# A scatter by one-hot matrices, from fp32 products with gated one-hots to one fp32r product over high and low halves

**Profiler page.** How to read it: one execution, slowest core, us unless ns; L and a number is a source line. 1 busy time by engine, 2 the same in 40 slices (tenths; PEclk the granted TensorE clock), 3 DMA queues, 4 the chain that set the end, 5 groups by cost and what they waited for, 6 DMA issues and landing times.

```text
span 1707.0 us, 41081 instructions
## 1 busy us (share of the span) xinstructions
PE 1537.3 (90%) x9745; PEld 1279.9 (75%) x9745; DVE 1369.6 (80%) x5491; ACT 928.7 (54%) x2498; POOL 1163.8 (68%) x2066
## 2 busy tenths in 40 slices
PE   5999999999899989999999888888149999999997
PEld 4999999999788865555555567777138888888886
DVE  4999999999799959999999979999955656666552
ACT  1655655656577746667666667777024333433331
POOL 2777677676588846777777777776025777777777
PEclk8999999999999979999999999999559999999999
DMA  3211011010000000000000000000011111111100
GB/s 88 90 30 31 28 30 31 27 32 23 1 1 0 0 1 1 0 0 0 0 0 0 0 2 0 0 0 0 2 63 53 56 55 56 54 57 55 55 28 26
DMA packets 58428, 41.69 MB, mean 24 GB/s; under 512 B 3938, under 2 KB 57867, under 8 KB 58380
## 3 DMA queue, kind: packets, MB, share of 16 engines
q1 hardware_dynamic: 57304, 40.76, 7.6%
q10 hardware_dynamic: 1076, 0.37, 0.1%
HBM read 32.90 MB, written 8.22 MB: 24 GB/s over the span
## 4 chain that ended last, share of the span: by engine, by line
PE 66%; DVE 18%; issue 6%; ACT 4%; POOL 3%; DVEq 1%; DMA 1%; ACTq 0%; POOLq 0%; SPq 0%
PE bank L674 7%; PE bank L642 7%; PE bank L934 6%; PE bank L900 6%; PE bank L908 5%; PE bank L775 4%; PE bank L922 4%; PE bank L660 3%; PE bank L664 3%; PE bank L684 3%; PE bank L727 3%; ACT narrow L1064 3%; PE bank L782 2%; DVE wvo L1466 2%; DVE wide L1249 2%
## 5 line engine op out<-in xcount | busy, mean ns | idle before, releaser
L579 POOL TENSOR_SCALAR wide<-tokenrow,narrow 128x248 f32<-128x248 f32 x256 | 312.9, 1235 | 10.7 <-POOL narrow L576 9.1
L1140 ACT ACTIVATE narrow<-bank,cols 128x244 f32<-128x244 f32 x256 | 104.8, 460 | 249.2 <-PE bank L900 249.2
L1064 ACT ACTIVATE narrow<-bank,narrow 124x128 f32<-124x128 f32 x512 | 146.2, 374 | 110.3 <-PE bank L782 110.3
L1643 DVE TENSOR_SCALAR wide<-bank,cols 128x244 f32<-128x244 f32 x128 | 60.6, 473 | 163.3 <-PE bank L908 162.0
L775 PE MATMUL bank<-wx,narrow 128*124 128x512 f32 x256 | 127.9, 622 | 26.8 <-DVE wvo L1466 26.8
L674 PEld LDWEIGHTS bank<-wide 128*124 128x124 f32 x1024 | 123.1, 189 | 34.1 <-issue 29.3
L509 POOL TENSOR_TENSOR wide<-wide,narrow 124x512 f32<-124x512 f32 x128 | 130.4, 1040 | 9.2 <-DVE narrow L1291 9.2
L934 PEld LDWEIGHTS bank<-narrow,wide 128*124 128x124 f32 x1024 | 123.0, 189 | 8.6 <-DVE narrow L1626 3.8
L934 PE MATMUL bank<-narrow,wide 128*124 128x128 f32 x1024 | 124.2, 275 | 5.6 <-POOL wide L579 4.0
L674 PE MATMUL bank<-wide 128*124 128x128 f32 x1024 | 124.3, 275 | 4.3 <-ACT wide L977 4.3
L642 PE MATMUL bank<-wide 128*124 128x128 f32 x1024 | 124.0, 275 | 4.6 <-DVE wx L1226 4.6
(11 more groups left out here) (234 smaller groups left out, 4484.6 us busy)
## 6 DMA issues: line engine op xcount, KB each, us to landing
narrow<-idxrows SPq DMA_DIRECT2D x64, 236.4 KB
wide<-in_x_dram SPq DMA_DIRECT2D x64, 64.0 KB
wide<-in_x_dram SPq DMA_DIRECT2D x64, 62.0 KB
out_dram<-h SPq DMA_DIRECT2D x64, 62.0 KB
wide<-in_x_dram SPq DMA_DIRECT2D x64, 61.5 KB
out_dram<-h SPq DMA_DIRECT2D x64, 61.5 KB
w<-in_L_ffn_W_dram SPq DMA_DIRECT2D x1, 1024.0 KB
wide<-in_L_ffn_beta_w_dram SPq DMA_DIRECT2D x1, 512.0 KB
```

The costliest lines, as they stand in the source:

```text
L579: nc.gpsimd.tensor_scalar(E_PT[(r - 8) % 2][:, k, :], tokenrow[:, :], col[:, 0, k:k + 1], col[:, 1, k:k + 1], ALU.is_equal, ALU.mult).then ...
L1064: last = fn(C_t[:, c, e, :], bank[4 + 2 * c][0:P, e * D:(e + 1) * D], ACT.Copy, scale=C_c[s][:, c, E // 2 + e:E // 2 + e + 1])
L1140: fn(E_hm[k][:, f, :], bank[3 + k][:, f * Q4 * K:(f + 1) * Q4 * K], ACT.Gelu, bias=b1col[:, e0 + k, f:f + 1], scale=1.0).then_inc(e_hm, 1)
```

**Old kernel.**

| What | Before |
|---|---|
| Time, median of 3 runs | 1709.03 us (1705.9 to 1709.13) |
| The profiled execution's own time | 1708.81 us |
| Its span in the trace | 1707.0 us |
| TensorE (PE) busy | 1537.3 us, 90% of the span |
| VectorE (DVE) busy | 1369.6 us, 80% |
| GpSimd (POOL) busy | 1163.8 us, 68% |
| ScalarE (ACT) busy | 928.7 us, 54% |
| Mean granted clock of TensorE | 0.965 of full speed |

**Computes.**

```python
def _L1_ffn_ref(x, Wg, W1, b1, W2, b2):
    S = softmax(x @ Wg, axis=-1)
    G, I = top_k(swapaxes(S, 1, 2), k)
    ex = take_along_axis(x[:, None], I[..., None], axis=2)
    hmid = gelu(einsum('bekh,ehf->bekf', ex, W1) + b1)
    out = einsum('bekf,efh->bekh', hmid, W2) + b2
    vals = G[..., None] * out
    return zeros_like(x).at[arange(b)[:, None, None], I].add(vals)
h = h + _L1_ffn_ref(_layernorm(h), ...)
```

**Change tried.** The gate is no longer multiplied into the one-hot matrix. GpSimd only compares and writes `E_PT` as fp32r; VectorE multiplies the gate into the expert outputs as it evicts the transposes (`E_v`). ScalarE then rounds `E_v` to fp32r (the high half of `E_vs`), and VectorE subtracts to get the low half. The scatter multiplies `E_PT` with both halves side by side, one fp32r product of 256 columns in place of an fp32 product of 128, and runs one step later, for image t-10. VectorE adds the two halves of the result to `h` in two additions, which now stand ahead of both evictions of the `down` products. GpSimd's compares also shift by one step, and the pipeline drains over one step more. The two new buffers lie in space that early weights occupy, and `wide` moves there too.

```diff
-        E_PT = [piece(128, NB, TP) for _ in range(2)]
+        E_PT = [sb(f"E_PT{s}", [128, NB, TP], F32R) for s in range(2)]
+        E_vs = [sb(f"E_vs{s}", [128, NB, 2, D], F32R) for s in range(2)]
...
 # GpSimd
-                b = t - 8
+                b = t - 9
                 if is_live(b, N):
                     wait(pool, e_O, b - 1)
...
-                        nc.gpsimd.tensor_scalar(E_PT[(r - 8) % 2][:, k, :], tokenrow[:, :], col[:, 0, k:k + 1],
-                                                col[:, 1, k:k + 1], ALU.is_equal, ALU.mult).then_inc(e_PT, 1)
+                        nc.gpsimd.tensor_scalar(E_PT[(r - 9) % 2][:, k, :], tokenrow[:, :], col[:, k:k + 1],
+                                                None, ALU.is_equal).then_inc(e_PT, 1)
 # TensorE
-                b = t - 9
-                if is_live(b, N):
-                    pe.wait_ge(e_vt, b + 1)
+                b = t - 10
+                if is_live(b, N):
+                    s = (r - 10) % 2
+                    pe.wait_ge(e_vl, b + 1)
                     pe.wait_ge(e_PT, NB * (b + 1))
                     wait(pe, e_o, b)
                     for c in range(C):
                         for k in range(NB):
-                            last = mm(bank[7][0:P, c * D:(c + 1) * D], E_PT[(r - 9) % 2][:, k, c * P:(c + 1) * P], E_v[:, k, :],
+                            last = mm(bank[7][0:P, c * 2 * D:(c + 1) * 2 * D], E_PT[s][:, k, c * P:(c + 1) * P],
+                                      E_vs[s][:, k, :, :].rearrange("p w d -> p (w d)"),
                                       start=(k == 0), stop=(k == NB - 1))
 # ScalarE, behind gelu(0)
+                b = t - 9
+                if is_live(b, N):
+                    act.wait_ge(e_vt, b + 1)
+                    wait(act, e_O, b - 1)
+                    copy(E_vs[(r - 9) % 2][:, :, 0, :], E_v).then_inc(e_vh, 1)
 # VectorE
                 b = t - 9
                 if is_live(b, N):
                     dve.wait_ge(e_VT, b + 1)
-                    wait(dve, e_O, b)
-                    v.tensor_copy(E_v.rearrange("p n d -> p (n d)"), bank[6][:, 0:NB * D]).then_inc(e_vt, 1)
+                    wait(dve, e_vl, b)
+                    v.tensor_tensor(E_v, bank[6][:, 0:NB * D].rearrange("p (n d) -> p n d", n=NB),
+                                    slotcol[:, 1, b, :].unsqueeze(2).broadcast_to([128, NB, D]),
+                                    ALU.mult).then_inc(e_vt, 1)
...
+                b = t - 9
+                if is_live(b, N):
+                    s = (r - 9) % 2
+                    dve.wait_ge(e_vh, b + 1)
+                    wait(dve, e_O, b - 1)
+                    v.tensor_tensor(E_vs[s][:, :, 1, :], E_v, E_vs[s][:, :, 0, :], ALU.subtract).then_inc(e_vl, 1)
+                b = t - 10
+                if is_live(b, N):
+                    part = bank[7][0:P, :].rearrange("p (c w d) -> p w c d", c=C, w=2)
+                    dve.wait_ge(e_O, b + 1)
+                    v.tensor_tensor(h[:, b], part[:, 0], h[:, b], ALU.add).then_inc(e_o1, 1)
+                    wait_apart(dve, e_o1, b + 1, c_set)
+                    v.tensor_tensor(h[:, b], part[:, 1], h[:, b], ALU.add).then_inc(e_o, 1)
                 if is_live(u, N):
                     down(0)
-                b = t - 9
-                if is_live(b, N):
-                    dve.wait_ge(e_O, b + 1)
-                    v.tensor_tensor(h[:, b], bank[7][0:P, 0:C * D].rearrange("p (c d) -> p c d", c=C), h[:, b],
-                                    ALU.add).then_inc(e_o, 1)
                 if is_live(u, N):
                     down(1)
```

More of the change, by code:

```diff
@@ L137, in audio_tower @@
             inv = early("inv", [NF, 2, TP])
+            wide = early("wide", [128, 64 * 256])
         E_P = [sb(f"E_P{s}", [P, C, E, K], F32R) for s in range(2)]
@@ L140, in audio_tower @@
         E_xl = [sb(f"E_xl{s}", [P, C, D], F32R) for s in range(2)]
-        sb("rest", [128, 3 * H * D + E * D + 2 * TP - 2 * C * E * K - 4 * C * D])
+        E_PT = [sb(f"E_PT{s}", [128, NB, TP], F32R) for s in range(2)]
+        E_vs = [sb(f"E_vs{s}", [128, NB, 2, D], F32R) for s in range(2)]
+        used = 2 * C * E * K + 4 * C * D + 2 * NB * TP + 4 * NB * D
+        early_words = 3 * H * D + E * D + 2 * TP
+        sb("rest", [128, early_words + 64 * 256 - used])
         h = sb("h", [P, N, C, D])
-        wide = sb("wide", [128, 64 * 256])
         narrow = sb("narrow", [128, 5600])
@@ L245, in audio_tower @@
         e_col = sem("e_col")
+        e_o1 = sem("e_o1")
         e_ix = [sem(f"e_ix{i}") for i in range(IXB)]
         t_own = [sem(f"t_own{i}") for i in range(2)]
-        (e_x, e_xh, e_xl, e_P, e_X, e_xe, e_PT, e_H, e_hm, e_V, e_v, e_VT, e_vt,
+        (e_x, e_xh, e_xl, e_P, e_X, e_xe, e_PT, e_H, e_hm, e_V, e_v, e_VT, e_vt, e_vh, e_vl,
          e_O, e_o) = [
             sem(s) for s in ("e_x e_xh e_xl e_P e_X e_xe e_PT e_H e_hm e_V e_v e_VT "
-                             "e_vt e_O e_o").split()]
+                             "e_vt e_vh e_vl e_O e_o").split()]
         e_out = [sem(f"e_out{i}") for i in range(2)]
@@ L372, in audio_tower @@
         T_gf = [piece(128, 2, KP) for _ in range(2)]
-        piece = carve(wide)
-        E_PT = [piece(128, NB, TP) for _ in range(2)]
+        piece = carve(wide, used - early_words)
         E_xe = [piece(D, E, Q4, K) for _ in range(2)]
@@ L380, in audio_tower @@
         E_ix = [piece(P, EK) for _ in range(IXB)]
-        E_col = [piece(128, 2, NB) for _ in range(2)]
+        E_col = [piece(128, NB) for _ in range(2)]
         E_hm = [piece(D, FC, Q4 * K) for _ in range(2)]
@@ L570, in phase_e @@
                     pool.wait_ge(t_slot, NG)
-                b = t - 8
+                b = t - 9
                 if is_live(b, N):
                     wait(pool, e_O, b - 1)
-                    col = E_col[(r - 8) % 2]
+                    col = E_col[(r - 9) % 2]
                     wait(pool, e_PT, NB * (b - 1))
-                    nc.gpsimd.tensor_copy(col, slotcol[:, :, b, :]).then_inc(e_col, 1)
+                    nc.gpsimd.tensor_copy(col, slotcol[:, 0, b, :]).then_inc(e_col, 1)
                     wait_apart(pool, e_col, b + 1, c_set)
                     for k in range(NB):
-                        nc.gpsimd.tensor_scalar(E_PT[(r - 8) % 2][:, k, :], tokenrow[:, :], col[:, 0, k:k + 1],
-                                                col[:, 1, k:k + 1], ALU.is_equal, ALU.mult).then_inc(e_PT, 1)
-            walk(pool, N, LEADE, UE, 8, phase_e)
+                        nc.gpsimd.tensor_scalar(E_PT[(r - 9) % 2][:, k, :], tokenrow[:, :], col[:, k:k + 1],
+                                                None, ALU.is_equal).then_inc(e_PT, 1)
+            walk(pool, N, LEADE, UE, 9, phase_e)
         @block.tensor
@@ L940, in phase_e @@
                     down(1)
-            walk(pe, N, LEADE, UE, TAILE, phase_e)
+            walk(pe, N, LEADE, UE, TAILE + 1, phase_e)
         @block.scalar
@@ L1644, in down @@
                                     b2col[:, e0 + k:e0 + k + 1], None, ALU.add).then_inc(e_v, 1)
+                b = t - 9
[11 more added lines that the diff above has]
+                    v.tensor_tensor(h[:, b], part[:, 1], h[:, b], ALU.add).then_inc(e_o, 1)
                 if is_live(u, N):
                     down(0)
-                b = t - 9
-                if is_live(b, N):
-                    dve.wait_ge(e_O, b + 1)
-                    v.tensor_tensor(h[:, b], bank[7][0:P, 0:C * D].rearrange("p (c d) -> p c d", c=C), h[:, b],
-                                    ALU.add).then_inc(e_o, 1)
                 if is_live(u, N):
                     down(1)
-            walk(dve, N, LEADE, UE, TAILE, phase_e)
+            walk(dve, N, LEADE, UE, TAILE + 1, phase_e)
 _INS = ['L0_tok_g1', 'L0_tok_b1', 'L0_tok_Wq', 'L0_tok_bq', 'L0_tok_Wk', 'L0_tok_bk', 'L0_tok_Wv', 'L0_tok_bv',
```

**Predicted.** The prediction took TensorE to bound the last stage: 54 steps x 0.8 = 43 us saved, about 4 us given back in the tail, total about 40 us, so 1668 us, range 1654 to 1688.

**Outcome.** New time over old: 0.9707, so faster.

The changed kernel takes 1657.63 us (median of 4 runs, 1656.24 to 1658.8) against 1707.86 us for the kernel before (4 runs, 1705.9 to 1709.13): a ratio of 0.9707, 95% interval 0.969 to 0.9723. It is faster by 50 us; 1668 us with a range of 1654 to 1688 had been predicted.

A forecast was written before the change was run, and what follows sets the result against it.

The forecast's parts named there:

- TensorE is the bound and the scatter's saving comes through whole: Last stage: TensorE, busy 98.30 of 100 us, loses 0.82 us a step and could run at 5.80 us, from 6.62.
- sum over the filled pipeline: Last stage: 54 steps with gather and scatter, 0.8 us saved in each, 43 us in all.
- Pricing the scatter by its columns: TensorE's scatter: 8 fp32r matmuls of 256 columns at 0.117 us each take 0.93 us, in place of 1.75 us.
- VectorE has room for its added work: VectorE, last stage: 4.14 us a step plus subtraction (0.7) and second residual add (0.41) makes about 5.3, under 5.80 us.
- some loss since the evictions come later: Last stage: some of the gain is lost to evictions that VectorE reaches later; no size given.
- some gain at every fourth step: Last stage: some of the lost gain is regained at every fourth step; no size given.
- The prediction's rival: VectorE's step: strided reads and waits add over 1.5 us, it bounds above 6.7 us, time about 1716 us; slower 0.04.
- The tail gives back 4 us: Emptying pipeline, a step longer: GpSimd's compares set the pace at 5.0 us a scatter, which costs about 4 us.

**Why the prediction was right, and where its terms were off.**

The change made the kernel faster by 50 us (1707.86 to 1657.63 us; 1668 had been predicted), and the main cause is TensorE's scatter: 8 matmul records of 256 fp32r columns in 0.95 us a step, where 16 records of 128 fp32 columns took 1.75 us; a step is one image of the last stage's pipeline. TensorE bounds the last stage before and after (98.30 and 97.01 of 100 us busy), and the step went from 6.62 to 5.80 us. With the scatter of the changed kernel run twice a step took 6.75 us and the kernel 1714.23 us, so the time on TensorE is worth what it takes there. With the rest of the change kept and only the scatter cut into 16 fp32r records of 128 columns, the kernel took 1706.64 us, so the rest of the change together gains next to nothing without the shorter scatter.

- **TensorE is the bound and the scatter's saving comes through whole: right.** The prediction said 0.82 us a step and a step of 5.80 us; both were measured, 0.80 us of it in the scatter itself. Its sum over the filled pipeline, 43 us, was a little low: 47.3 us were measured. There are 55 steps with gather and scatter after the change, not 54, and they took 320.1 us (1293.28 to 1613.37 us) where the last 55 took 365.8 us before (1297.07 to 1662.91 us), 45.8 us less. One more step runs without a scatter while the pipeline fills: it took 5.2 us where the old one with a scatter took 6.6 us.
- **Pricing the scatter by its columns: right in its number, incomplete as a rule.** It took eight times 0.117 us from the gather's time per column, and 0.95 / 8 = 0.119 was measured. But the same 2048 fp32r columns as 16 products of 128, one for each half, take 1.69 us, and that kernel takes 1706.64 us, within 0.2% of before. So going to fp32r with the same number of columns saved nothing by itself; the two halves had to stand side by side, so that one record, with its load of weights, serves 256 columns. Whether the record or its load sets the 0.106 us between records of 128 columns is not shown.
- **VectorE has room for its added work: right, but only by the new order, which the prediction took for a loss.** The new order has the two additions to the residual ahead of both evictions of `down`. The prediction put VectorE's work at 5.3 us of a 5.80 us step; 0.8205 x 5.80 = 4.76 us were measured. It counted on some loss since the evictions come later, and on some gain at every fourth step. Neither came: TensorE's wait before the transposes of every fourth step is 5.7 us in 10 waits before and 7.3 us in 12 after (1300 to 1570 us), 0.57 and 0.61 us each. That the order was worth much was not foreseen. With the two additions put back behind the first eviction the kernel takes 1683.51 us, 26 us more: VectorE then idles 1.37 us a step for the first `down` product, does additions and evictions late, and holds up TensorE's gather in 28 of 43 steps, with a step of 6.28 us. So the total of an engine's work did not decide it; its order behind the producer did. The order is worth about half of the gain, in the sense that it is lost without it; by itself it was not run on the kernel before. The prediction's rival, VectorE as the bound at above 6.7 us a step, had a price that does not reach that: 4.14 + 1.5 = 5.64 us of work is under the 5.80 us of TensorE. Waits alone did lengthen the step in the kernel with the additions put back, to 6.28 us with VectorE busy 73.72 of 100 us, but not to 6.7.
- **The tail gives back 4 us: this step failed.** The pipeline drains over one step more, and GpSimd's compares were said to set the pace there at 5.0 us a scatter. In fact the tail from the first step without a gather to the end became 4.0 us shorter (44.1 to 40.1 us). GpSimd does not set the pace over all of it: TensorE, with a few evictions between, did for 26 of the 44 us before the change and for 17 of the 40 us after it, in shorter steps. And with one operation less a compare fell from 1242 to 970 ns in the full stage; the prediction had named this as possible and left it out of the sum. With a multiplication by ones put back into the compares they take 1242 ns again, the tail is 45.8 us, and the kernel takes 1664.52 us, while the full step stays at 5.81 us. So even at the old price of a compare the tail gives back 1.7 us and not 4, and the cheaper compare is worth about 7 us of the time, 5.7 us of it in the tail. It needs the shorter scatter for that: with the cheaper compares and a scatter of 1.69 us (16 records of 128 columns) or 1.90 us (run twice) the tail was 45.0 and 44.7 us.
- **What stays open.** 2.3 us of the difference between the two spans lie ahead of the last stage, where the change moved only the places of buffers. In the four other variants the first gather began at 1253.85, 1254.77, 1254.33 and 1254.30 us, against 1255.96 before and 1253.69 after the change; no run tells whether the places or chance did that, and the times of the kernel before spread over 4.8 us (1705.0 to 1709.84 us in 14 runs).

**What to carry to other kernels.**

Look at split operands where both halves can share one record and its load of weights: put them side by side along the moving columns, and look at the rate per record, not only at the columns. When the bounding engine gets shorter, look next at the engine that follows it in lockstep: work whose input comes early belongs ahead of the wait for a later product. And price the fill and the tail by the engine that sets the pace there, with its own instruction's new form.

**What the runs showed of the hardware.**

- TensorE, at a granted clock of 1.00 of full speed: an fp32 record of 128 columns came every 1.75 / 16 = 0.109 us, two of them for each product; an fp32r record of 256 columns every 0.119 us; one of 128 columns every 0.106 us, hardly faster than the fp32 record. The Trainium skill, page "TensorE: Matmul & The Clock Gate", section "LDWEIGHTS (loading the stationary operand)", puts a load at its columns over 1.2 in nanoseconds; an estimate from it for 124 columns is 103 ns. In the run with two products of 128 columns a single load shows as about 0.19 us, but loads overlap, 16 in 1.91 us; the 0.106 us between its records lies near the estimate, and no run separates the load from the record as what paced them.
- GpSimd: a `tensor_scalar` of 128x248 takes 1242 ns with two operations and 970 with one, with the same fp32r output.
- GpSimd's work slows VectorE's. With the second operation back in the compares, VectorE's own instructions are the same, but its compare over 124x488 takes 647 ns in place of 581 (637 in the kernel before, whose compares on GpSimd took 1242 ns too), and it is busy 87.84 of 100 us in place of 82.05 (1400 to 1500 us), 0.35 us a step. That is most of the 0.5 us that the prediction had too much for VectorE. The Trainium skill, page "SBUF — State Buffer", section "Who interferes with whom", says that VectorE's `tensor_scalar` can take up ports that it shares with GpSimd, where one of the two then waits; the longer times beside longer compares agree with that, though no run took GpSimd's compares away.
